# Two places and an earlier request for GpSimd's rows of B, and tiles of its own for the softplus

### Which function is being tuned?

```python
def _selective_scan(x, x_proj_w, dt_proj_w, dt_proj_b, A_log, Dp):
    A = -jnp.exp(A_log)
    dbc = jnp.einsum('bld,nd->bln', x, x_proj_w)
    delta, Bm, Cm = jnp.split(dbc, [DT_RANK, DT_RANK + D_STATE], axis=-1)   # 32, 16, 16
    delta = jax.nn.softplus(jnp.einsum('blr,dr->bld', delta, dt_proj_w) + dt_proj_b)
    deltaA = jnp.exp(delta[..., None] * A)
    BX = delta[..., None] * Bm[:, :, None, :] * x[..., None]
    # hs[l] = deltaA[l] * hs[l-1] + BX[l]
    y = jnp.einsum('blds,bls->bld', hs, Cm)
    return y + Dp * x

xn = _layernorm(x)                                  # x: (8, 1024, 128)
s = scan(xn) + scan_b(xn[:, ::-1])[:, ::-1]         # two sets of weights
h = relu(s0 * (concat(xn, -xn) @ W0)) * 2           # W: +1 or -1; 256 -> 512 -> 512 -> 128
h = relu(s1 * (h @ W1)) * 2
out = x + s * silu(s2 * (h @ W2))
```

### What was edited?

`B_sb` gets two places, used in turn, each with its own semaphore. SyncE asks for a set six units before its first unit instead of three, once GpSimd has finished its last product with the set two before. `small` and `pos` of the softplus are tiles of their own instead of names for `delta` and `u`. The waits for copies out of `delta` and `u` move: from ScalarE's first softplus steps to GpSimd's sum that writes `delta` (`delta_copied`) and to VectorE's product that writes `u` (`u_copied`).

```diff
--- before.py
+++ after.py
@@ -102,7 +102,7 @@
         store_bc_0=21, softplus_0=24, silu=28, gate_y=U + 3, exp_1=U + 4,
         small_1=U + 3, skip_term=U + 5, softplus_1=U + 7, store_bc_1=U + 2, load_delta_0=(25, 27, U, U + 1),
         load_delta_1=(9, 12, 17, 17), load_u_0=(26, 27, 27, 28), load_u_1=(12, 11, 12, 14), 
-        load_residual=21, load_x=26, store=U + 4, set_ahead=3, sum=4)
+        load_residual=21, load_x=26, store=U + 4, set_ahead=3, B_ahead=6, sum=4)
 
     start = [
         (1, (), (), "turn", 0, 0), (1, (), (), "turn", 0, 1), (1, (), (), "delta", 0, 0),
@@ -162,13 +162,14 @@
         ez = sb("ez", [D, L])
         delta = sb("delta", [D, L])
         u = sb("u", [D, L])
-        small, pos = delta, u
+        small = sb("small", [D, L])
+        pos = sb("pos", [D, L])
         bc = sb("bc", [P, BANK])
         bc_rows = nc.dram_tensor("bc_rows", [2, 2 * S, L], F32).ap()
 
         d_rep = sb("d_rep", [P, BLOCKS + D_TWICE, L])
         u_rep = sb("u_rep", [P, BLOCKS + U_TWICE, L])
-        B_sb = sb("B_sb", [P, L])
+        B_sb = sb("B_sb", [P, RING, L])
         C_rep = sb("C_rep", [P, RING, L])
 
         h = sb("h", [P, NH, L])
@@ -230,7 +231,7 @@
         bc_stored = sem("bc_stored")
         d_rep_loaded = [sem(f"d_rep_loaded{n}") for n in range(BLOCKS + D_TWICE)]
         u_rep_loaded = [sem(f"u_rep_loaded{n}") for n in range(BLOCKS + U_TWICE)]
-        B_sb_loaded = sem("B_sb_loaded")
+        B_sb_loaded = [sem(f"B_sb_loaded{n}") for n in range(RING)]
         C_rep_loaded = [sem(f"C_rep_loaded{n}") for n in range(RING)]
         bc_ready = sem("bc_ready")
         B_rep_ready = sem("B_rep_ready")
@@ -312,6 +313,19 @@
             for r in range(SL):
                 eng.dma_start(rep[r:P:SL, slot, :], source[g * CH:(g + 1) * CH, :]).then_inc(loaded[slot], 16)
 
+        def delta_copied(eng, b, d):
+
+            for g in range(BLOCKS):
+                after(eng, d_rep_loaded[slot_of(D_TWICE, 1 - d, g)],
+                      16 * SL * (times_loaded(D_TWICE, b, 0, g) if d else times_loaded(D_TWICE, b - 1, 1, g)))
+            after(eng, u_ready, HALVES * (2 * b + d))
+
+        def u_copied(eng, b, d):
+
+            for g in range(BLOCKS):
+                after(eng, u_rep_loaded[slot_of(U_TWICE, 1 - d, g)],
+                      16 * SL * (times_loaded(U_TWICE, b, 0, g) if d else times_loaded(U_TWICE, b - 1, 1, g)))
+
         block = ctx.enter_context(nc.Block())
 
 
@@ -358,9 +372,9 @@
             def load_B(b, m):
 
                 d, t, g = place(m)
-                pb, s = (b, m - 1) if m else (b - 1, UNITS - 1)
+                pb, s = (b, m - BLOCKS - 1) if m > BLOCKS else (b - 1, UNITS + m - BLOCKS - 1)
                 after(sp, bx_gpsimd_ready, by_gpsimd(pb, s) + 1)
-                spread_set(B_sb[:], d, t * SL, B_sb_loaded)
+                spread_set(B_sb[:, t % RING, :], d, t * SL, B_sb_loaded[t % RING])
 
             def load_C(b, m):
 
@@ -397,20 +411,21 @@
                 spread_block(sp, u_rep, u, slot_of(U_TWICE, 0, 2), 2, u_rep_loaded)
                 sp.wait_ge(bc_stored, 16 * HALVES)
                 spread_set(C_rep[:, 0, :], 0, S, C_rep_loaded[0])
-                spread_set(B_sb[:], 0, 0, B_sb_loaded)
+                spread_set(B_sb[:, 0, :], 0, 0, B_sb_loaded[0])
                 spread_block(sp, u_rep, u, slot_of(U_TWICE, 0, 3), 3, u_rep_loaded)
                 spread_block(sp, d_rep, delta, slot_of(D_TWICE, 0, 3), 3, d_rep_loaded)
                 spread_set(C_rep[:, 1, :], 0, S + SL, C_rep_loaded[1])
+                spread_set(B_sb[:, 1, :], 0, SL, B_sb_loaded[1])
                 load_x(1)
-                sp.wait_ge(bx_gpsimd_ready, 1)
-                spread_set(B_sb[:], 0, SL, B_sb_loaded)
 
             def units(i, now=True, following=True, more=True):
                 for s in range(LEAD if now else UNITS, UNITS + LEAD):
                     if not now:
                         if s == UNITS + 2 * BLOCKS - AT["set_ahead"]:
                             load_C(0, 2 * BLOCKS)
-                            load_B(0, 2 * BLOCKS)
+                        for m in (2 * BLOCKS, 3 * BLOCKS):
+                            if s == UNITS + m - AT["B_ahead"]:
+                                load_B(0, m)
                     else:
                         for d, b, ready in ((1, i, now), (0, i + 1, following)):
                             if not ready:
@@ -423,6 +438,8 @@
                         m = s + AT["set_ahead"]
                         if m % BLOCKS == 0 and (m < UNITS or following):
                             load_C(*((i, m) if m < UNITS else (i + 1, m - UNITS)))
+                        m = s + AT["B_ahead"]
+                        if m % BLOCKS == 0 and (m < UNITS or following):
                             load_B(*((i, m) if m < UNITS else (i + 1, m - UNITS)))
                     if s == AT["load_residual"] and now:
                         load_residual(i)
@@ -482,16 +499,19 @@
             def softplus(b, d):
 
                 after(pool, log1p_ready, HALVES * (2 * b + d + 1))
+                delta_copied(pool, b, d)
                 pool.tensor_tensor(delta[:], small[:], pos[:], ALU.add).then_inc(delta_ready, 1)
 
-            def input_term(b, s):
+            def input_term(b, s, followed):
 
                 d, t, g = place(s)
                 slot = slot_of(U_TWICE, d, g)
+                if s % GROUPS == GROUPS - BLOCKS - 1 and followed:
+                    after(pool, bc_stored, 16 * HALVES * (2 * b + d + 2))
                 after(pool, u_rep_loaded[slot], 16 * SL * times_loaded(U_TWICE, b, d, g))
-                after(pool, B_sb_loaded, 16 * (SETS * (2 * b + d) + t + 1))
+                after(pool, B_sb_loaded[t % RING], 16 * (SETS // RING * (2 * b + d) + t // RING + 1))
                 after(pool, ch_ready, UNITS * b + s - NH + 1)
-                pool.tensor_tensor(h[:, s % NH, :], u_rep[:, slot, :], B_sb[:], ALU.mult)\
+                pool.tensor_tensor(h[:, s % NH, :], u_rep[:, slot, :], B_sb[:, t % RING, :], ALU.mult)\
                     .then_inc(bx_gpsimd_ready, 1)
 
             def times_C(b, s, followed):
@@ -523,7 +543,7 @@
                         softplus(i + 1, 1)
                     m = s + BX_AHEAD
                     if on_gpsimd(m) and ((now and m < UNITS) or (following and m >= UNITS)):
-                        input_term(*((i, m) if m < UNITS else (i + 1, m - UNITS)))
+                        input_term(*((i, m) if m < UNITS else (i + 1, m - UNITS)), m < GROUPS or following)
 
             inverse(0)
             units(-1, UNITS, UNITS + LEAD, now=False)
@@ -571,10 +591,6 @@
 
                     after(act, delta_ready, phase)
                     after(act, small_ready, phase)
-                    if half == 0:
-                        for g in range(BLOCKS):
-                            after(act, u_rep_loaded[slot_of(U_TWICE, 1 - arg, g)],
-                                  16 * SL * (times_loaded(U_TWICE, b, 0, g) if arg else times_loaded(U_TWICE, b - 1, 1, g)))
                     act.activation(ez[:, cols(half)], src[:], ACT.Abs, bias=bias_dt[:, arg:arg + 1])
                     act.activation(pos[:, cols(half)], src[:], ACT.Relu, bias=bias_dt[:, arg:arg + 1])\
                         .then_inc(z_taken, 1)
@@ -624,10 +640,7 @@
                 after(act, z_taken, HALVES * (phase + 1))
                 act.activation(ez[:], ez[:], ACT.Exp, scale=-1.0).then_inc(e_ready, 1)
                 after(act, e_ready, phase + 1)
-                after(act, u_ready, HALVES * phase)
-                for g in range(BLOCKS):
-                    after(act, d_rep_loaded[slot_of(D_TWICE, 1 - d, g)],
-                          16 * SL * (times_loaded(D_TWICE, b, 0, g) if d else times_loaded(D_TWICE, b - 1, 1, g)))
+                after(act, delta_ready, phase)
                 act.activation(small[:], ez[:], ACT.Identity, scale=-0.5, bias=1.0).then_inc(slope_ready, 1)
 
             def log_half(phase, half, bank):
@@ -799,6 +812,8 @@
             def delta_times_x(b, d, half, bank, use):
                 after(dve, delta_ready, 2 * b + d + 1)
                 after(dve, work_full[bank], use + 1)
+                if half == 0:
+                    u_copied(dve, b, d)
                 dve.tensor_tensor(u[:, cols(half)], work[bank][:], delta[:, cols(half)], ALU.mult).then_inc(u_ready, 1)
 
             def input_term(b, s):
```

### Where does the old version spend its time?

The page is one execution under the profiler, slowest core; times in us unless marked ns, Lnnn a source line. Parts: engine busy times, 40 slices in busy tenths (PEclk is TensorE's granted clock), DMA queues, the critical chain, the costliest instruction groups (busy, mean ns, idle before and its releaser), DMA issues.

```text
span 943.5 us, 11263 instructions
## 1 busy us (share of the span) xinstructions
PE 757.1 (80%) x2550; PEld 273.6 (29%) x2550; DVE 876.9 (93%) x921; ACT 615.0 (65%) x977; POOL 865.1 (92%) x417
## 2 busy tenths in 40 slices
PE   6887878969779796997878787796977979689764
PEld 4332322323233231332223232232322323133221
DVE  5889999999999999999999989999999989999994
ACT  5556776577675767658676676657767576765552
POOL 3399999999999999999999999899999999999995
PEclk8899999999899998999989899998989979999897
DMA  1736556483755738455483655747365482755630
GB/s 47 207 81 182 165 153 189 139 206 111 194 157 149 218 96 244 138 140 172 147 254 95 189 152 158 199 139 195 122 181 162 143 231 72 207 148 157 198 98 22
DMA packets 71680, 147.59 MB, mean 156 GB/s; under 512 B 12904, under 2 KB 38376, under 8 KB 71664
## 3 DMA queue, kind: packets, MB, share of 16 engines
q1 hardware_dynamic: 71664, 147.42, 55.0%
HBM read 76.07 MB, written 6.29 MB: 87 GB/s over the span
## 4 chain that ended last, share of the span: by engine, by line
DVE 22%; issue 21%; ACT 17%; PE 16%; SPq 9%; POOL 7%; DMA 4%; DVEq 1%; ACTq 0%; POOLq 0%
DVE h L835 19%; SPq L313 9%; ACT decay L560 8%; PE work L969 7%; POOL ch L507 5%; DMA d_rep<-delta 3%; ACT x_in L617 2%; PE y L939 2%; DVE h L813 2%; POOL h L494 2%; ACT u L579 1%; DMA B_sb<-bc_rows 1%; PE work L961 1%; PE B_rep L929 1%; ACT ez L578 1%
## 5 line engine op out<-in xcount | busy, mean ns | idle before, releaser
L835 DVE TENSOR_TENSOR_SCAN h<-decay,h 128x512 f32<-128x512 f32 x512 | 616.2, 1239 | 35.9 <-ACT decay L560 27.8
L507 POOL TENSOR_TENSOR ch<-h,C_rep 128x1024 f32<-128x1024 f32 x256 | 598.3, 2359 | 15.8 <-DVE h L835 15.4
L560 ACT ACTIVATE decay<-d_rep,neg_A 128x512 f32<-128x512 f32 x512 | 348.4, 688 | 190.0 <-DVE h L835 165.5
L969 PE MATMUL work<-h,w 128*128 128x512 f32 x512 | 247.1, 624 | 41.8 <-ACT bc L586 29.3
L494 POOL TENSOR_TENSOR h<-u_rep,B_sb 128x1024 f32<-128x1024 f32 x80 | 188.9, 2361 | 44.2 <-DMA u_rep<-u 28.4
L813 DVE TENSOR_TENSOR h<-u_rep,B_rep 128x1024 f32<-128x1024 f32 x176 | 211.0, 1199 | 2.8 <-PE B_rep L929 2.6
L969 PEld LDWEIGHTS work<-h,w 128*128 128x128 f32 x512 | 94.1, 194 | 187.5 <-issue 156.9
L939 PE MATMUL y<-ch,gather 128*32 128x512 f32 x1024 | 128.9, 622 | 17.6 <-POOL ch L507 17.6
L965 PE MATMUL work<-xnT,w 128*128 128x512 f32 x128 | 85.9, 784 | 45.5 <-ACT h L588 37.2
L929 PE MATMUL B_rep<-bc,select 32*128 32x512 f32 x256 | 73.1, 647 | 3.2 <-ACT bc L586 3.2
L590 ACT ACTIVATE h<-work,s_net 128x512 f32<-128x512 f32 x64 | 43.6, 681 | 46.9 <-PE work L969 46.8
(11 more groups left out here) (95 smaller groups left out, 494.3 us busy)
## 6 DMA issues: line engine op xcount, KB each, us to landing
C_rep<-bc_rows SPq DMA_DIRECT2D x64, 512.0 KB, 4.4
B_sb<-bc_rows SPq DMA_DIRECT2D x64, 512.0 KB, 4.9
d_rep<-delta SPq DMA_DIRECT2D x248, 128.0 KB, 3.1
u_rep<-u SPq DMA_DIRECT2D x248, 128.0 KB, 2.7
x_in<-in_x SPq DMA_DIRECT2D x8, 512.0 KB, 4.1
x_res<-in_x SPq DMA_DIRECT2D x8, 512.0 KB, 5.4
out<-x_res SPq DMA_DIRECT2D x16, 256.0 KB, 2.3
bc_rows<-bc SPq DMA_DIRECT2D x32, 64.0 KB, 1.7
```

The costliest lines, as they stand in the source:

```text
L507: pool.tensor_tensor(ch[:, s % NCG, :], h[:, s % NH, :], C_rep[:, t % RING, :], ALU.mult)\
L560: act.activation(decay[:, k, :], d_rep[:, slot, steps(s, k)[1]], ACT.Exp, scale=neg_A[:, d, at:at + 1])\
L835: dve.tensor_tensor_scan(into, a, into, initial, ALU.mult, ALU.add).then_inc(scanned[k], 1)
L969: last = pe.matmul(dst[:], w1[:, t, arg * P:(arg + 1) * P], h1[:, t, :], start=(t == 0), stop=(t == FM - 1))
```

### How fast was the old version?

| what | value |
|---|---|
| median of three runs | 947.72 us (946.08 to 947.72) |
| profiled execution | 945.35 us, span 943.5 us |
| VectorE busy | 876.9 us, 93% |
| GpSimd busy | 865.1 us, 92% |
| ScalarE busy | 615.0 us, 65% |
| TensorE busy | 757.1 us, 80% |
| VectorE's scans, L835: idle before, waiting for ScalarE's decay | 27.8 us |
| GpSimd's products with C, L507: idle before, waiting for VectorE's scans | 15.4 us |
| chain that ended last: VectorE, ScalarE, TensorE, SyncE's queue, GpSimd | 22%, 17%, 16%, 9%, 7% |
| one set of B into `B_sb` | 64 issues of 512 KB, 4.9 us from issue to landing |

### What was predicted before the run?

The boundary loop from u through SyncE's copies and delta's third block to VectorE's scan was taken to bind; gains off it counted nothing, one more issue per boundary added 4.2 us: 947.7 + 4.2 = 951.9 us, range 946.5 to 958.5 us.

### What happened to the run time?

The edit cost 0.59% of the run time.

The kernel takes 952.35 us with the change (median of 8 runs, 949.09 to 956.89) against 946.0 us before (median of 8, 943.37 to 950.62). The ratio is 1.0059, 95% interval 1.0038 to 1.0081. The ratios in this text are estimates on record with their intervals, and differ by up to 0.13% from the quotient of the two medians (here 1.0067). The profiled execution took 954.12 us, its span is 952.3 us.

What follows compares the result with a forecast made beforehand.

Steps and rivals of the forecast that it cites:

- What bounds the boundary: At each batch boundary one loop bounds: VectorE finishes u, SyncE issues copies, delta's third block lands, ScalarE decays, VectorE scans.
- This term: SyncE's run ahead of delta's third block gets one more issue, 0.60 us; 7 boundaries x 0.6 us = 4.2 us.
- a later landing: At a boundary, the extra 512 KB may delay the last landing of 4.64 us: up to 1.4 us each, or 10 us.
- GpSimd's waits for B don't reach the end: GpSimd's 15.4 us of waits in 7 boundaries go away, but it will only wait for VectorE's scans later.
- The rival: GpSimd's gain reaches the end through earlier products with C and sums; half of 15.4 us outweighs the issue: 944.2 us; faster 0.12.
- The softplus's own tiles: ScalarE's 2.6 us of waits for copies of u go, but its 2.45 us idle for delta at the boundary swallows the gain.
- The new waits of the softplus: The softplus's moved waits look already met where they stand; no time was put on them.
- One step of the reading: At the boundary, the third block of delta was taken as the block that lands behind SyncE's run and holds the decay.

### Why was the prediction right?

The forecast was slower, 951.9 us; measured were 952.35 us, and a ratio of 1.0059 where 951.9 over 947.7 is 1.0044. That the two times are 0.45 us apart is partly luck. The forecast started from 947.7 us, the median of three runs, and the kernel before took 946.0 us as the median of eight; the loss itself was some 5.6 us by the ratio, against a forecast of 4.2 us.

**What bounds the boundary: right.** The prediction held that at each of the seven batch boundaries the time is set by a loop: VectorE completes u, SyncE issues copies without a break, a block of delta lands, ScalarE makes the decay, VectorE scans. In the chain of waits of the kernel after, at the boundary near 480 us, this loop is the chain, and it grew from 21.64 us (u complete to ScalarE's decay) to 23.47 us.

**The main cause of the slowdown: one more set of B in SyncE's run, ahead of the last blocks of delta.** SyncE issues all copies one after another. Asking for B six units ahead instead of three puts two sets between u and the third block of delta instead of one, and SyncE reaches that block 1.02 us later in the mean of the seven boundaries (16.00 us behind its first copy of u instead of 14.98 us). Runs show it. With the request moved back to three units ahead, and the two places and the softplus's tiles kept, the kernel took 946.63 us, ratio 0.9999 (0.9978 to 1.0021). With the request for B alone changed it took 954.59 us, ratio 1.0086 (1.0065 to 1.0108). And the kernel before with one extra copy per batch at that place, which nothing reads, took 953.05 us with 4 KB in it, ratio 1.0041, and 956.48 us with 512 KB, ratio 1.0074.

**The size: undersized by a third. This term is the step that missed.** The term was 7 boundaries x 0.6 us = 4.2 us, the price of one issue. VectorE's idle times at the boundaries sum to 11.33 us after and 5.17 us before, so it was 0.88 us a boundary, 6.2 us. It came in SyncE's issuing. Of the 1.02 us by which the run ahead of the third block grew in the mean, the set's own place in the queue is 0.63 us. The twelve copies of u behind it took 8.26 instead of 7.93 us (0.33 us), and the four copies of delta between the set and them 2.76 instead of 2.68 us. The prediction put these slower issues at nothing. It had allowed up to 1.4 us a boundary for a later landing instead, and in the mean there was none: from the third block's first issue to ScalarE's decay it was 6.56 us after and 6.63 us before. At the boundary near 480 us alone the last landing did take 5.29 instead of 4.64 us. The traces compare like this (the run ahead of the third block, mean of seven boundaries, beside the ratio of the times):

| kernel | run, us | ratio |
|---|---|---|
| before | 14.98 | 1 |
| before, with the softplus's tiles of its own | 15.06 | 0.9986 |
| the change, B three units ahead | 15.20 | 0.9999 |
| the change, B four units ahead | 15.03 | 1.0044 |
| before, with an extra copy of 4 KB | 15.73 | 1.0041 |
| B alone, six units ahead | 15.84 | 1.0086 |
| the change, B six units ahead | 16.00 | 1.0059 |
| before, with an extra copy of 512 KB | 16.05 | 1.0074 |

Every kernel whose run is longer by 0.7 us or more is slower. One is slower with the run of before, that with B four units ahead; it is told below. The account leaves a part open: the ratio follows the run only roughly, and TensorE's clock, told at the end, likely has a share in it. The DMA engines are busy 85.3% of the stretch from 469 to 495 us before, as the view of DMA traffic has it (packets, MB, share of 16 engines):

```profile
q1 hardware_dynamic: 2967, 6.32, 85.3%
```

So bytes may well lengthen the issues behind them; that they do is argued from these durations (the run was 15.73 us with 4 KB and 16.05 us with 512 KB), since the times of these two kernels have overlapping intervals. On this the Trainium skill, page "DMA: Bandwidth & Descriptors", section "Issuing engines are not separate DMA queues", says that issue time is "usually small relative to the DMA itself". The trace agrees for a single copy: most issues take 0.53 to 0.65 us, and a copy of 128 KB lands in a median of 2.7 to 3.4 us. But with 23 issues in a row ahead of the third block (24 with the change), the issues fill most of the 15 to 16 us.

**GpSimd's waits for B don't reach the end: right.** They were 15.4 us and are gone, and GpSimd waits 27.7 us for VectorE's scans instead of 15.4, and 15.0 us for ScalarE in the softplus instead of 3.2. The rival, that about half of these waits would be won at the end, fell. The kernel before with a 512 KB copy at that place took 956.48 us, ratio 1.0074 (1.0046 to 1.0102), with GpSimd waiting 24.1 us for B. The earlier request for B alone put as many bytes there and took GpSimd's waits for B away. It took 954.59 us, ratio 1.0086 (1.0065 to 1.0108), where half of 24.1 us won would have made it 1.3% faster than the other. The Trainium skill, page "DMA: Bandwidth & Descriptors", section "Rules for kernel authors", has for overlap "Issue the DMA early, do compute, wait on its semaphore late". The trace agrees that this removes the wait, 15.4 us, and it shows the price here: SyncE issues in one order, and early for one copy was 1.02 us later for the block of delta behind it.

**The softplus's own tiles: the gain was called swallowed, and that holds only in the old order.** Alone they gave 945.9 us, ratio 0.9986 (0.9968 to 1.0005), which can't be told from nothing. Beside the earlier B they may matter: with the tiles shared, ScalarE waited 7.8 us for copies of u, with tiles of their own not at all, and the kernels took 954.59 and 952.35 us. The intervals of the two ratios, 1.0086 and 1.0059, overlap, so a gain isn't shown. The new waits of the softplus were met where they stand: neither GpSimd's sum nor VectorE's product ever waits for a copy.

**One step of the reading was too narrow.** I had named the third block of delta as the copy that matters. With the request four units ahead the second set stands behind the third block and ahead of the fourth, and the kernel still took 952.18 us, ratio 1.0044 (1.0028 to 1.0061). ScalarE then waited for both blocks, 31.8 us in 16 waits against 19.9 us in 9. With the set behind both blocks, three units ahead, no loss could be measured (ratio 0.9999). That the wait for the fourth block is the cost is argued from these two runs: in the one trace of the kernel with four units ahead, its fastest execution, VectorE waited 28.8 us for the decay against 27.8 us before.

### What carries over to other kernels?

Before a load is moved earlier, list what the same queue issues between its new and its old place, and ask whether the chain of waits runs through any of it: here 15.4 us of waits on an engine off the chain were traded for 6 us on it. Where a queue issues without a break and the chain waits for its end, count an extra entry by its issue time, not by its bytes: one of 0.57 us and 4 KB per batch made the run 0.75 us longer and the kernel 0.4% slower here. Look also at the block behind the late one. If it was just in time, it can become the next to wait for, and the new entry then has to go behind it too.

### What was not expected?

TensorE's clock falls in the middle of some batches, and VectorE pays. The same stretch of two batches of the kernel after, in the view by windows (start to end, length, then busy time and instructions of TensorE, its weight loads, VectorE, ScalarE and GpSimd, then the granted clock, the DMA share and GB/s):

```profile
549.00:559.00 10.00, 7.70 (x28) 2.52 (x30) 8.00 (x8) 8.47 (x16) 9.70 (x5) 0.96 0.92 272
662.00:672.00 10.00, 8.73 (x19) 3.08 (x18) 7.02 (x7) 8.19 (x16) 8.61 (x5) 0.63 0.84 272
```

At 0.63 of full clock the stretch mixes the levels of 2.4 and 1.2 GHz, while at 0.96 it is nearly all at 2.4 GHz. TensorE had sat idle for 4.33 us, waiting for ScalarE's normalisation, a few us earlier in both batches. Where the clock falls, VectorE waits 1.13 us for a decay at this place instead of 0.19 us, since ScalarE, which works in order, first waits 1.71 us for a projection's result instead of 0.76 us. In the traces this happened in 1 of 7 batches before and in 3 of 7 after, which is an estimated 1.9 us more of VectorE's waits, at 0.94 us each. With the 6.2 us at the boundaries and the 1.6 us in the start-up that makes 9.7 us, more than the 8.8 us between the two spans, so these shares are rough. The other traces line up with the times: 1 of 7 with the change and B three units ahead and 2 with the softplus's tiles alone, which aren't slower; 3 of 7 with the 4 KB copy and with B alone, and 4 with the 512 KB copy, which are. The trace with B four units ahead, the fastest execution of its kernel, has 1. The executions show the same side by side: of the eight after, the four under 951 us had a mean clock of 0.917 to 0.924, the four above 954 us 0.910 to 0.921. Whether the delay at the boundary brings the fall about, or only stands beside it, no run here tells.
